# Building the input terms of a selective scan in single groups instead of pairs of groups, on GpSimd

## What was changed

GpSimd now issues one instruction per group: it has 512 input terms of 128x1024 instead of 256 of 128x2048. Each instruction waits for the ring, and in the first unit for the spread rows of B, for its one group alone. VectorE and the reload of B wait for one group as well. Besides, the tables of slots are changed: group 4 goes from GpSimd to VectorE and group 3 from VectorE to GpSimd for the C product; the softplus of the next unit is issued one slot earlier on ScalarE and VectorE, and its product with the hidden values one slot later on GpSimd; and some projections, convolutions, layer norm pieces and output pieces move by one or two slots.

```diff
-PAIR = 2
-POOL_GROUPS = [(0, 2, 4, 5)] * ET
+POOL_GROUPS = [(0, 2, 3, 5)] * ET
-PROJECT = [12, 17, 22, 28, 32, 37, 42, 46]
-TAP = [16, 19, 26, 31, 36, 41, 46, 50]
-CONV = [17, 19, 29, 31, 37, 42, 46, 50]
+PROJECT = [12, 17, 22, 28, 32, 37, 42, 47]
+TAP = [16, 19, 26, 31, 36, 41, 46, 51]
+CONV = [17, 19, 29, 32, 37, 42, 46, 51]
...
-LN1_STATS, LN1_NORM = [2, 2, 2, 5], [5, 5, 6, 6]
+LN1_STATS, LN1_NORM = [2, 2, 2, 3], [5, 5, 6, 6]
-TIMES_DT = {50: (0,), 51: (1,), 53: (2, 3), 56: (4,), 57: (5, 6, 7)}
+TIMES_DT = {51: (0, 1), 53: (2, 3), 56: (4,), 57: (5, 6, 7)}
-DT_OF_UNIT = (0, 4, 4, 6)
+DT_OF_UNIT = (0, 3, 3, 7)
-OUT = [[2, 2, 6], [10, 11, 12], [18, 18, 21], [26, 26, 27]]
-FIN_STATS = [7, 14, 22, 33]
+OUT = [[2, 2, 5], [10, 11, 12], [18, 18, 21], [26, 26, 27]]
+FIN_STATS = [7, 14, 24, 33]
-FIN_XF = [13, 20, 31, 37]
-XF_TURN = [14, 20, 30, 36]
+FIN_XF = [11, 21, 29, 37]
+XF_TURN = [14, 22, 30, 36]
...
-        def wait_input(eng, ch, e, g):
-            eng.wait_ge(g_dbu, ch.at(ET * NG // PAIR, e * NG // PAIR + g // PAIR + 1))
...
-                            wait_input(sp, ch.prev(), ET - 1, g)
+                            sp.wait_ge(g_dbu, ch.at(ET * NG, g + 1 - NG))
...
                 if e == 0:
-                    for k in range(g, g + PAIR):
-                        pool.wait_ge(s_b[k], ch.at(16, 16))
-
-                pool.wait_ge(t_sum, ch.group(e, g + PAIR - RING))
+                    pool.wait_ge(s_b[g], ch.at(16, 16))
+
+                pool.wait_ge(t_sum, ch.group(e, g + 1 - RING))
                 nc.gpsimd.tensor_tensor(
-                    h_buf[:, g % RING:g % RING + PAIR].rearrange("p r n t -> p (r n) t"),
-                    dtu[:, e % 2, :].unsqueeze(1).to_broadcast((P, PAIR * GN, CH)),
-                    b_bc[:, g * GN:(g + PAIR) * GN, :], ALU.mult).then_inc(g_dbu, 1)
+                    h_buf[:, g % RING], dtu[:, e % 2, :].unsqueeze(1).to_broadcast((P, GN, CH)),
+                    b_bc[:, g * GN:(g + 1) * GN, :], ALU.mult).then_inc(g_dbu, 1)
...
                     e, g = divmod(s, NG)
-                    if g % PAIR == 0:
-                        input_term(now, e, g)
+                    input_term(now, e, g)
...
             def scan(ch, e, g):
-                wait_input(dve, ch, e, g)
+                dve.wait_ge(g_dbu, ch.group(e, g + 1))
```

## The program it belongs to

```python
dA = jnp.exp(dts[..., None] * A[None, None])
dBu = dts[..., None] * Bm[:, :, None, :] * hs_ble[..., None]

def step(state, inp):
    a, bu, c = inp
    state = a * state + bu
    y = jnp.einsum('ben,bn->be', state.astype(dtype), c)
    return (state, y)
init = jnp.zeros((b, E, N), dtype=dtype)          # E = 1024 channels, N = 16 states
_, ys = lax.scan(step, init, (dA.transpose(1, 0, 2, 3), dBu.transpose(1, 0, 2, 3), Cm.transpose(1, 0, 2)))
scan_out = ys.transpose(1, 2, 0)
y = (scan_out + hidden * D[None, :, None]) * jax.nn.silu(gate)
```

## Where the time went without the edit

| | before |
|---|---|
| time, median of 3 runs | 2825.25 us (2824.37 to 2826.53) |
| the profiled execution's own time | 2825.25 us |
| span of the profiled execution | 2823.6 us |
| PE busy | 2608.4 us (92%) |
| PE weight loads busy | 1177.9 us (42%) |
| DVE busy | 2167.0 us (77%) |
| ACT busy | 1530.9 us (54%) |
| POOL busy | 2143.0 us (76%), 1014 instructions |
| mean granted TensorE clock | 0.981 |

### One profiled run, no edit

The page is one execution under the profiler, slowest core; times in us unless marked ns, Lnnn a source line. Parts: engine busy times, 40 slices in busy tenths (PEclk is TensorE's granted clock), DMA queues, the critical chain, the costliest instruction groups (busy, mean ns, idle before and its releaser), DMA issues. The chain is left out here.

```text
span 2823.6 us, 26787 instructions
## 1 busy us (share of the span) xinstructions
PE 2608.4 (92%) x6576; PEld 1177.9 (42%) x6576; DVE 2167.0 (77%) x2767; ACT 1530.9 (54%) x2593; POOL 2143.0 (76%) x1014
## 2 busy tenths in 40 slices
PE   6889999999999999999999999987879999999998
PEld 2334343443433343443434334332324446665443
DVE  3689899989989998998999999899525522224666
ACT  3747656765965776596577668655321112222443
POOL 0799999999999999999999999999416640002764
PEclk9999999999999999999999999998989999999999
DMA  4423511131141122113113111310155335886542
GB/s 145 180 82 102 193 34 53 47 129 61 45 144 42 53 77 104 56 42 140 53 49 118 59 60 34 128 41 15 41 198 181 125 121 184 272 271 221 165 127 83
DMA packets 130497, 301.72 MB, mean 107 GB/s; under 512 B 22848, under 2 KB 23104, under 8 KB 125856
## 3 DMA queue, kind: packets, MB, share of 16 engines
q1 hardware_dynamic: 96928, 243.61, 25.9%
q0 software_dynamic: 25088, 39.59, 4.2%
q10 hardware_dynamic: 8320, 16.78, 1.6%
HBM read 243.05 MB, written 101.19 MB: 122 GB/s over the span
## 5 line engine op out<-in xcount | busy, mean ns | idle before, releaser
L485 POOL TENSOR_TENSOR h_buf<-dtu,b_bc 128x2048 f32<-128x2048 f32 x256 | 1159.6, 4542 | 14.1 <-issue 7.8
L865 PE MATMUL y_p<-h_buf,ident 128*128 128x512 f32 x2048 | 977.8, 609 | 70.8 <-POOL h_buf L499 68.2
L669 ACT ACTIVATE a_p<-dts,par 128x512 f32<-128x512 f32 x1024 | 664.2, 681 | 391.8 <-DVE h_buf L1026 301.5
L499 POOL TENSOR_TENSOR h_buf<-h_buf,c_bc 128x1024 f32<-128x1024 f32 x256 | 605.4, 2366 | 53.9 <-DVE h_buf L1015 43.7
L865 PEld LDWEIGHTS y_p<-h_buf,ident 128*128 128x128 f32 x2048 | 388.1, 194 | 586.1 <-issue 445.7
L1015 DVE TENSOR_TENSOR_SCAN h_buf<-a_p,state,h_buf 128x512 f32<-128x512 f32 x256 | 313.2, 1266 | 30.1 <-POOL h_buf L485 27.0
L1015 DVE TENSOR_TENSOR_SCAN h_buf<-a_p,h_buf 128x512 f32<-128x512 f32 x256 | 297.6, 1204 | 35.7 <-POOL h_buf L485 29.5
L1015 DVE TENSOR_TENSOR_SCAN a_p<-a_p,state,h_buf 128x512 f32<-128x512 f32 x256 | 314.1, 1273 | 5.3 <-ACT a_p L669 1.4
L1026 DVE TENSOR_TENSOR h_buf<-a_p,c_bc 128x1024 f32<-128x1024 f32 x256 | 311.6, 1217 | 3.3
L1015 DVE TENSOR_TENSOR_SCAN a_p<-a_p,h_buf 128x512 f32<-128x512 f32 x256 | 298.4, 1211 | 6.2 <-ACT a_p L669 3.2
L797 PE MATMUL hid_p<-xnt,wp 128*128 128x512 f32 x448 | 213.3, 598 | 17.0 <-DVE edge L989 11.9
(11 more groups left out here) (178 smaller groups left out, 3204.3 us busy)
## 6 DMA issues: line engine op xcount, KB each, us to landing
b_bc<-bc_scratch SPq DMA_DIRECT2D x64, 512.0 KB, 9.7
c_bc<-bc_scratch SPq DMA_DIRECT2D x64, 512.0 KB, 9.6
we<-in_wexp SPq DMA_DIRECT2D x32, 1024.0 KB, 7.0
wp<-in_wpack SPq DMA_DIRECT2D x66, 256.0 KB, 2.7
xe_scratch<-xft ACTq DMA_DIRECT2D x8, 2048.0 KB, 7.6
xe<-xe_scratch SPq DMA_DIRECT2D x32, 512.0 KB, 3.8
ye_scratch<-yo POOLq DMA_DIRECT2D x32, 512.0 KB, 7.3
wg<-in_wgate SPq DMA_DIRECT2D x56, 256.0 KB, 2.7
```

The costliest lines, as they stand in the source:

```text
L485: nc.gpsimd.tensor_tensor(h_buf[:, g % RING:g % RING + PAIR].rearrange("p r n t -> p (r n) t"), dtu[:, e % 2, :].unsqueeze(1).to_broadcast ...
L499: nc.gpsimd.tensor_tensor(h_buf[:, g % RING], h_buf[:, g % RING], c_bc[:, g * GN:(g + 1) * GN, :], ALU.mult).then_inc(g_cp, 1)
L669: nc.scalar.activation(bank_of(g, k), dts[:, e % 2, :], ACT.Exp, scale=a_neg[:, e, n:n + 1]).then_inc(a_exp, 1)
L865: mm = nc.tensor.matmul(y_p[:], ident[:], h_buf[:, g % RING, k, :], start=False, stop=(g == NG - 1 and k == GN - 1))
```

## A guess before measuring

No single engine sets the scan's pace; POOL, DVE and PE hand groups around. Overhead of 31 us less 13 us for finer grain gives 18 us, partly hidden in POOL's idle time: about +12 us, 2837 us, range 2815 to 2858 us.

## Timing with the edit

New time over old: 1.0099, so slower.

| | before | after |
|---|---|---|
| time, median | 2825.28 us (2824.37 to 2826.53, 4 runs) | 2851.69 us (2850.27 to 2857.24, 4 runs) |
| the profiled execution's own time | 2825.25 us | 2851.49 us |
| its span | 2823.6 us | 2849.8 us |
| PE busy | 2608.4 us | 2617.7 us |
| DVE busy | 2167.0 us | 2171.5 us |

The change makes the kernel slower: the medians differ by 26 us, and the ratio, in which more runs of the changed kernel are counted, is 1.0099 with a 95% interval of 1.0087 to 1.0112. POOL has 41.9 us more of busy time. PE, with the same instructions, has 9.3 us more, at a granted clock of 0.979 and not 0.981. The costly instructions of DVE and ACT take as long as before (the scans 1204 to 1274 ns at both times, the decays 681 and 680 ns).

A forecast was written before the change was run, and what follows sets the result against it.

The forecast's parts named there:

- 13 us given back for the finer grain: In the scan, groups ready about 2.2 us earlier shorten DVE's waits, giving back a third to a half of 31 us.
- the moved slots put at nothing: In the engines' queues, moved slots and the exchange of groups 3 and 4 move work without adding any: 0 us.
- More instructions on POOL cost time: In the scan, work added to POOL reaches the end in part; slower by over 0.2% had chance 0.60.
- The size of the term: On POOL, halving the input terms adds 0.12 us per pair back to back, 31 us for 256 pairs.
- How much hides: POOL's idle time, about 7 us a chunk before C products, hides part of 18 us, leaving about +12 us.
- The rival of the prediction: DVE's and PE's waits on POOL shrink 28 us against 15 us exposed overhead; faster by over 0.2%, chance 0.25.

## Looking back

### Why the prediction was right in its direction and too small by half

The main cause of the slowdown of about 26 us is the fixed cost of a POOL instruction, paid 256 times more, about 38 us of POOL's time. With each paired input term cut in two and nothing else changed, the kernel lost 20 us; with as much time taken off POOL's C products, the changed kernel got 11 to 16 us back. The rest, 6 us by the first measure and 10 to 15 us by the second, goes with the new order of work. Two steps of the prediction failed: 13 us given back for the finer grain, of which the runs show nothing, and the moved slots put at nothing.

- **More instructions on POOL cost time.** This was forecast, and it is shown by three runs. With each paired term cut in two at the same place, and no table changed, the kernel took 2848.25 us against 2828.62 us, 0.70% more. With the pairs kept and a 0.14 us memset behind each, it took 2840.38 us. With 0.15 us taken off each of POOL's 256 C products in the changed kernel, by leaving out the last 36 of 512 tokens, the loss against the kernel before fell from 0.99% to 0.42%.
- **The size of the term was read too small.** The prediction took 0.12 us per pair, 31 us in all, from one C product (2.31 us) and one paired term (4.50 us). The two halves took 4.63 us back to back, and paired terms in a row 4.48 us: 0.15 us, 38 us in all. The Trainium skill, page "GPSIMD Engine Reference", section 3.1, names two software dispatch steps ahead of each GpSimd instruction and gives 4497 ns for an fp32 `tensor_tensor` add with N=2048. The trace agrees: the multiply of that size took 4542 ns here. That half of the size takes 2361 ns is from the trace of the changed kernel.
- **The credit for the finer grain was the step that failed most.** The prediction gave back 13 us because VectorE could start on the first group of a pair about 2.2 us earlier. VectorE's waits for these terms did shrink, from 32.4 to 13.3 us in six chunks, when the pairs were cut in place, but the waits of TensorE (PE) for POOL's C products grew from 33.7 to 39.7 us. The time did not shrink: that kernel lost about 20 us, where the kernel in which 256 memsets took about the same POOL time without any finer grain lost 12 us. The edges of the two intervals (0.53% and 0.65%) leave room for a credit of 3 or 4 us at most. The granted clock was lower in the first (0.973 to 0.976 against 0.979 to 0.984), which blurs this; in the last chunk, where POOL was busy 238.71 of 239 us before the change, both cost the same 5.5 us. Starting a consumer earlier was worth nothing there, since the producer sets the rate.
- **How much hides was put as one number for all chunks, and it differs by kind.** The prediction hid 6 of 18 us in POOL's idle time. Of the 38 us the cut in place really brought out 20. In the last chunk all of it came out (5.5 us for 4.8 us added). In the three chunks that are the second of a sequence and not the last, where POOL was busy 228.74 of 247 us and VectorE 232.90 us, 3.7 us came out for 14.4 us added; in the three that are the first of a sequence and not the first of all, where POOL was the busiest engine (232.82 of 240 us), it was 6.6 us for 14.4 us. A mean of waits over six chunks, which leaves the last one out, does not show this.
- **The moved slots and the exchange of groups 3 and 4 were put at nothing, because they move work without adding any.** Taken alone they were worth more than the fixed cost. The new tables alone, with pairs, cost 1.53% (about 42 us). Single terms, one in each slot, with the old tables cost 2.43% (about 69 us), 49 us more than the same instructions at the places of the pairs; that the second term of each pair moves one slot back in POOL's queue had no term in the prediction at all. Together they cost 0.99%. In the changed kernel the three chunks that are the second of a sequence and not the last are 10.9 us longer in sum than before (748.9 against 738.0 us), 3.7 us of it is what the cut in place costs there, and giving POOL 0.15 us back per C product took nothing off them: 748.9 us both times, while POOL's wait for scans in one such chunk rose from 10.6 to 16.0 us. So about 7 us there go with the order. TensorE's clock does not hide a gain: in the one of these chunks in which it was busy 2.0 us less than before the products were shortened, the chunk became only 0.5 us shorter. The waits that grew are TensorE's ahead of the next chunk's projections, for the convolution and the layer norm: 23.4 us in six chunks before, 22.7 us with the pairs cut in place, 37.0 us with the tables alone, 41.2 us in the changed kernel. That these waits cost the time is not shown, and which table entry causes them is open. Issuing POOL's product for the next unit one slot earlier, as before the change, removed 6.7 us of POOL's idle time and left the median where it was (2851.87 us, a loss of 0.76% with an interval that just touches that of the changed kernel).
- **The rival of the prediction, a gain to about 2812 us** from shorter waits, did not happen, though the waits between the engines that it counted on did shrink.
- **The forecast time** was 2837 us, +12, against 2851.69 us, +26. From 12 to 26, with the run with the pairs cut in place as the measure: 13 us of credit that no run shows, 6 us of the order that had been put at zero, and 7 us by which the term of 31 us was too small, less 12 us because of the 38 us not 6 but about 18 stayed hidden. The direction was right for the reason given; that the sum came as near as it did is in part luck, since the large credit and the small amount hidden cancelled.

Open stays how the 20 and the 6 us should be divided within the changed kernel. Cutting in place costs 20 us with the old tables; taking as much POOL time away again from the changed kernel returns 11 us by the profiled runs and 16 us by the ratios. TensorE's clock is not excluded as a small part: in the three chunks that are the second of a sequence and not the last, it was busy 4.8 us longer in sum than before, with the same instructions, at a granted clock of 0.99 and not 0.99 to 1.00.

### What to carry to other kernels

Look for the stage in which the engine that gets more instructions has no idle time, and charge the full fixed cost there; charge less where it waits. Waits of the others for that engine are no credit by themselves: one of them shrank by half here while another grew and the kernel became slower. And an in-order queue with hand-set slots is one design with its block size: smaller blocks spread over the slots with the old tables, or the new tables with the old blocks, cost about 2.5 and 1.5 times as much as both together, so neither half can be priced at zero, and neither alone tells what both will cost.

### What the runs showed of the hardware

- A POOL tensor_tensor in fp32 with 2048 elements per partition takes 4542 ns, with 1024 2361 ns, with 952 2204 ns. From the first two, an element costs (4542 - 2361) / 1024 = 2.13 ns and the fixed part of the recorded time is about 180 ns, of which about 0.15 us is left when instructions follow each other without a wait (4.63 us for two of 1024, 4.48 us for one of 2048).
- A memset of 128x128 occupies POOL for 0.14 us, nearly as much as cutting one paired term in two costs. With 256 of them the kernel took 12 us more.
- A POOL instruction that reads the result of the POOL instruction directly ahead of it started 0.16 us late. It did so in almost every unit of the changed kernel (46 times, 7.7 us, in six chunks), where one other instruction between the two had hidden it before (4 times, 1.2 us).
